# The fp16 convolutions of two layers rearranged, and the Fourier tables made in the first stage

## What was changed

- `conv16_phase` loads the first 96 and the last 32 partitions separately, with rows aligned, 9 rows instead of 10, so that each normalising pass is one instruction on 128 partitions. In layer 1 a second load (`realign`) puts the last 32 partitions' rows back for the residual, and all 8 strips of a sample have buffers of their own.
- In layer 1 ScalarE makes the two 32-partition copies into `down_hi`, and VectorE evicts in two halves of 1024 columns. In layer 3 ScalarE evicts, and VectorE corrects the two edge columns and the first and last row.
- ScalarE normalises three strips ahead, VectorE copies two strips ahead; loops go by sample, with the aggregate of the statistics inside.
- Group scalars of layers 1 and 3, weights and the first strips' normalising share one block; the clears go to GpSimd. Only the lower border row of layer 3's input is still written.
- The Fourier tables are made in `x_stats` by GpSimd, ScalarE and TensorE. The tile statistics there are combined by vector operations on whole tensors in place of 256 aggregate instructions.

```diff
+        with ExitStack() as tables:
+            row_m = tables.enter_context(nc.sbuf_tensor("row_m", [P, 2, 2, 2, W], FP16))
+            col_m = tables.enter_context(nc.sbuf_tensor("col_m", [P, 2, 2, 3, W], FP16))
+            with ExitStack() as tiles:
+                tile_scale = tiles.enter_context(nc.sbuf_tensor("tile_scale", [P, B, PAIRS * TC], FP32))
+                tile_bias = tiles.enter_context(nc.sbuf_tensor("tile_bias", [P, B, PAIRS * TC], FP32))
+                x_stats(nc, B, t, keep, tile_scale, tile_bias, row_m, col_m)
+                conv_phase(nc, B, t, keep, "l0", t["xr"], dram["x1"], (t["w0"],), COL_B0, tile_scale, tile_bias)
+            conv16_phase(nc, B, t, keep, "l1", dram["x1"], dram["x2"], (t["w1"],), None)
+            group_scalars(nc, B, keep, 1, COL_B1)
+            fourier_phase(nc, B, t, keep, row_m, col_m, dram["x2"], dram["both"], dram["x3"])
         conv16_phase(nc, B, t, keep, "l3", dram["x3"], dram["h"], (t["w3_p"], t["w3_d"]), COL_DWB)
         sample_phase(nc, B, t, keep, dram["x3"], dram["h"], t["out"])
-def x_stats(nc, B, t, keep, tile_scale, tile_bias):
+def x_stats(nc, B, t, keep, tile_scale, tile_bias, row_m, col_m):
...
+            link = Chain(dve, chain)
+            dve.wait_ge(const_in, 48)
+            alpha = keep["cols"][:, COL_ALPHA:COL_ALPHA + 1]
...
-            for b in range(B):
-                for n in range(NTILE):
-                    ins = nc.vector.bn_aggr(tile_stats[:, b, n, :],
-                                            raw_stats[:, 2 * (b * PAIRS + n // TC):2 * (b * PAIRS + n // TC) + 2, n % TC, :])
-            link(ins)
-            mu, var = tile_stats[:, :, :, 0], tile_stats[:, :, :, 1]
+            entries = raw_stats[:, :, :, :].rearrange("p (n s) c (e v) -> p n s (c e) v", s=2, v=3)
+            part = float(TW * GS // 2)
+            mu, var = tile_mean[:, :, :], tile_var[:, :, :]
+            flat_mu, flat_var = (x.rearrange("p b n -> p (b n)") for x in (mu, var))
+            pairs = lambda x: x.rearrange("p n (c e) -> p (n c) e", e=2)
+            link(nc.vector.tensor_tensor(over[:, :, :], entries[:, :, 0, :, 1], entries[:, :, 1, :, 1], ALU.add))
+            link(nc.vector.reduce_sum(flat_mu, pairs(over[:, :, :]), axis=AX.X))
+            link(nc.vector.tensor_scalar(flat_mu, flat_mu, 0.25, None, ALU.mult))
+            centre = flat_mu.rearrange("p (n c) -> p n c", c=TC).unsqueeze(3).to_broadcast([P, B * PAIRS, TC, 2])
+            for s in range(2):
+                link(nc.vector.tensor_tensor(dev[:, :, s, :].rearrange("p n (c e) -> p n c e", e=2),
+                                             entries[:, :, s, :, 1].rearrange("p n (c e) -> p n c e", e=2), centre,
+                                             ALU.subtract))
+            flat_dev = dev[:, :, :, :].rearrange("p n s c -> p (n s c)")
+            link(nc.vector.tensor_tensor(flat_dev, flat_dev, flat_dev, ALU.mult))
+            link(nc.vector.scalar_tensor_tensor(flat_dev, raw_stats[:, :, :, :].rearrange("p n c (e v) -> p (n c e) v", v=3)[:, :, 2],
+                                                1.0 / part, flat_dev, ALU.mult, ALU.add))
+            link(nc.vector.tensor_tensor(over[:, :, :], dev[:, :, 0, :], dev[:, :, 1, :], ALU.add))
+            link(nc.vector.reduce_sum(flat_var, pairs(over[:, :, :]), axis=AX.X))
+            link(nc.vector.tensor_scalar(flat_var, flat_var, 0.25, None, ALU.mult))
...
+        @block.gpsimd
+        def _(pool):
+            link = Chain(pool, table)
+            pool.wait_ge(chain, reached["alpha"])
+            pool.wait_ge(dft_in, 32)
+            link(nc.gpsimd.tensor_scalar(ph[:, :], nsq[:, :], float(np.pi), None, ALU.mult))
+            link(nc.gpsimd.tensor_scalar(ph[:, 0:NPH - 2], ph[:, 0:NPH - 2], col(7), 1.0 / W, ALU.mult, ALU.mult))
+            link(nc.gpsimd.tensor_scalar(ph[:, NPH - 2:NPH], ph[:, NPH - 2:NPH], col(9), 1.0 / W, ALU.mult, ALU.mult))
...
+            for v in range(2):
+                for kk in range(4):
+                    for im in range(2):
+                        link(nc.gpsimd.tensor_scalar(chirped[:, v, kk, im, :], dft[:, v, kk, :], c2[:, im, kk % 2:kk % 2 + 1],
+                                                     None, ALU.mult))
...
+            for part, whole in ((row_m, row_f), (col_m, col_f)):
+                link(nc.gpsimd.tensor_scalar(whole[:, :, :, :], whole[:, :, :, :], UP, None, ALU.mult))
+                link(nc.gpsimd.tensor_copy(part[:, 0, :, :, :], whole[:, :, :, :]))
+                link(nc.gpsimd.tensor_tensor(part[:, 1, :, :, :], whole[:, :, :, :], part[:, 0, :, :, :], ALU.subtract))
...
-        if padded is not None:
-            @block.sync
-            def _(sp):
-                sp.wait_ge(mean_ready, padded_turn + 1)
-                for g in (0, G + 1):
-                    sp.dma_start(padded[:, :, g, :].rearrange("b p w -> p b w"), rows[:, :, :]).then_inc(rows_out, 16)
-                sp.wait_ge(rows_out, 32 * (padded_turn + 1))
...
+            def load(b, s):
+                k, r = s % LB, s % RB
+                for first, last, above in ((0, 3 * C, 0), (3 * C, P, 1)):
+                    skip = 1 if above and s == 0 else 0
+                    count = UP_ROWS - (1 if (s == 0 and above) or (s == STRIPS - 1 and not above) else 0)
+                    at = 1 + s * GS - above + skip
+                    sp.dma_start(raw[r][first:last, skip:skip + count, :], src[bass.ds(b, 1), first:last, at:at + count, :]
+                                 .rearrange("a p g w -> (a p) g w")).then_inc(loaded[k], 16)
+            def realign(b, s):
+                sp.dma_start(raw[s % RB][3 * C:P, 0:GS, :], src[bass.ds(b, 1), 3 * C:P, 1 + s * GS:1 + (s + 1) * GS, :]
+                             .rearrange("a p g w -> (a p) g w")).then_inc(old_loaded[s % LB], 16)
...
+            def body(b, last):
+                after = None if last else sp.snap(b + 1)
+                for s in range(STRIPS):
+                    n = b * STRIPS + s
+                    s5, later = (s + LB + 1) % STRIPS, (s + LB + 1) // STRIPS
+                    s1, next_ = (s + 1) % STRIPS, (s + 1) // STRIPS
+                    if not (last and (later if fused else next_)):
+                        sp.wait_ge(up_done, n * 2 + (N0 * 2 + 4))
+                    if not (last and later):
+                        load(after if later else b, s5)
+                    if not fused and not (last and next_):
+                        realign(after if next_ else b, s1)
+                    if fused:
+                        sp.wait_ge(fixed, n + 1)
+                    else:
+                        sp.wait_ge(taken[s % 2], b * STRIPS + (s // 2 * 2 + 3))
+                    store(b, s)
...
+            def normalise(b, s, n, u2):
+                k = s % LB
+                act.wait_ge(loaded[k], (b * 2 + (Z * 2 + s // LB + 1)) * 32)
+                act.wait_ge(tile_done[k % 2], u2 + (Z * STRIPS + 3))
+                act.wait_ge(lo_done, n + (N0 + 1))
+                act.sem_inc(act_passed, 1)
+                for out in (inside(up_hi[k][:, :]), exact[k % 2][:, :, :]):
+                    nc.scalar.activation(out, raw[s % RB][:, :, :], ACT.Identity, bias=n_bias[:, bass.ds(b, 1)],
+                                         scale=n_scale[:, bass.ds(b, 1)]).then_inc(up_done, 1)
+            def shift_hi(s, n):
+                k = s % LB
+                act.wait_ge(whole_hi, n + (N0 + 1))
+                for part in (slice(0, C), slice(3 * C, P)):
+                    ins = nc.scalar.activation(down_hi[k][part, :], up_hi[k][part, PW:PW + ROWS], ACT.Identity)
+                ins.then_inc(shifted_hi, 1)
+            def evict(b, s):
+                h = s % 2
+                act.wait_ge(stored[h], (b * (STRIPS // 2) + (Z * (STRIPS // 2) + s // 2)) * 16 + 1)
+                act.wait_ge(stat_w, b * STRIPS + (N0 + s - 1))
+                for j in range(2):
+                    act.wait_ge(tile_done[h], b * STRIPS + (Z * STRIPS + s // 2 * 2 + 6 + j))
+                    nc.scalar.activation(res[h][:, j * 1024:(j + 1) * 1024],
+                                         ps[:, h, 2 * j:2 * j + 2, :].rearrange("p j n -> p (j n)"), ACT.Identity,
+                                         bias=size[:, 6:7], scale=size[:, 4:5]).then_inc(taken[h], 1)
+            def body(b, last):
+                after = None if last else act.snap(b + 1)
+                for s in range(STRIPS):
+                    n, s3, later = ahead(b, s, 3)
+                    if not (last and later):
+                        normalise(after if later else b, s3, n, b * STRIPS + (s + 3) // 2 * 2)
+                    n, s2, later = ahead(b, s, 2)
+                    if not fused and not (last and later):
+                        shift_hi(s2, n)
+                    if fused:
+                        evict(b, s)
+            act.wait_ge(norm_ready, was_ready + 1)
+            act.wait_ge(cleared, (was_ready + 1) * 2 * LB)
+            for s in range(3):
```

(217 more changed lines are left out.)

331 lines of the change are left out of this document (143 added, 188 removed).

## The computation

```python
# layer 0
x = x + _L0_conv_ref(_gn(x), ...)   # norm of 16 tiles of 64x64 over the batch, PReLU, 3x3 convolution inside each tile
# layer 1
x = x + _L1_conv_ref(_gn(x), W, b)  # 3x3 convolution, 32 to 32 channels
# layer 2
x = x + _L2_conv_ref(_gn(x), alpha, w)  # 2-d fractional Fourier transform, modulus and angle mixed over channels
# layer 3
x = x + _L3_conv_ref(_gn(x), ...)   # 1x1 projection, depthwise 3x3, batch norm, gelu, two offsets, bilinear sampling

def _gn(v, G=16, eps=1e-5):
    g = v.reshape(B_, G, C_ // G, H_, W_)
    m = jnp.mean(g, axis=(2, 3, 4), keepdims=True)
    s = jnp.var(g, axis=(2, 3, 4), keepdims=True)
    return ((g - m) / jnp.sqrt(s + eps)).reshape(v.shape)
```

## Baseline

| | |
|---|---|
| median of 3 runs | 11187.13 us |
| profiled execution, its own time / span | 11190.34 / 11188.2 us |
| busy: TensorE, VectorE, ScalarE, GpSimd | 9206.5 (82%), 9461.2 (85%), 7809.1 (70%), 4962.5 us (44%) |
| mean granted TensorE clock | 0.938 of full speed |
| GpSimd's `up_lo` of one strip | 4.41 us |

### Profiler output for the unedited kernel

One profiled execution on the slowest core, in us unless ns is written; L12 is line 12 of the kernel. 1 busy time (PEld: TensorE's weight loads), 2 busy tenths in 40 slices (PEclk: granted clock), 3 DMA queues, 4 the chain that ended last, 5 costly groups with the idle time before them and its releaser, 6 DMA issues. The chain is left out here.

```text
span 11188.2 us, 143599 instructions
## 1 busy us (share of the span) xinstructions
PE 9206.5 (82%) x47174; PEld 3900.1 (35%) x47174; DVE 9461.2 (85%) x10783; ACT 7809.1 (70%) x5262; POOL 4962.5 (44%) x1540
## 2 busy tenths in 40 slices
PE   0499996888869999999999999996688876666666
PEld 0133332444424444444444444442344432222222
DVE  9777777999957888888888888885799988888888
ACT  0477776999847777777777777773699975555555
POOL 0377774444412222222222222220344449999998
PEclk9999998999989999999999999997899997777777
DMA  9566665666624666666666666666566668777776
GB/s 376 217 229 230 230 230 188 242 243 239 231 63 116 209 207 209 209 209 209 208 209 209 209 209 210 209 210 231 217 241 244 239 229 286 273 272 274 275 273 229
DMA packets 776600, 2528.62 MB, mean 226 GB/s; under 512 B 62064, under 2 KB 464880, under 8 KB 596208
## 3 DMA queue, kind: packets, MB, share of 16 engines
q1 hardware_dynamic: 776560, 2528.15, 65.9%
HBM read 1579.99 MB, written 947.91 MB: 226 GB/s over the span
## 5 line engine op out<-in xcount | busy, mean ns | idle before, releaser
L1336 PE MATMUL ft_psb<-ft_col_m,ft_zh 128*128 128x512 f16 x8192 | 2436.5, 379 | 0.0
L748 POOL TENSOR_TENSOR l_up_lo<-l_exact,l_up_hi 128x2304 f16<-128x2304 f32 x256 | 1129.4, 4412 | 1744.2 <-ACT l_exact L736 1744.2
L1064 PE MATMUL sp_ps<-sp_h,sp_woff 128*128 128x512 f32 x2048 | 1229.8, 756 | 746.0 <-DVE sp_res L1120 737.1
L1394 POOL CAST ft_xh<-ft_raw 128x2048 f16<-128x2048 f32 x128 | 241.9, 1890 | 3537.5 <-DVE ft_raw L1491 3537.5
L775 PE MATMUL l_ps<-l_up_hi,l_w_hi 128*64 128x512 f16 x3072 | 1192.1, 388 | 446.8 <-DVE l_down_lo L846 445.5
L1336 PE MATMUL ft_psb<-ft_col_m,ft_zl 128*128 128x512 f16 x4096 | 1552.4, 379 | 0.0
L522 PE MATMUL l_ps<-l_pad,l_wt 128*64 128x512 f32 x6144 | 1321.6, 593 | 37.8 <-POOL l_pad L423 37.8
L736 ACT ACTIVATE l_up_hi<-l_raw,l_n_bias,l_n_scale 96x2304 f16<-96x2304 f32 (+1 forms) x512 | 1182.0, 2309 | 196.0 <-DMA l_raw<-x_dram 120.6
L1325 PE MATMUL ft_psa<-ft_row_m,ft_xh 128*128 128x512 f16 x4096 | 1223.5, 380 | 81.9 <-POOL ft_xl L1396 42.5
L1485 DVE SCALAR_TENSOR_TENSOR ft_zl<-ft_psa,ft_zh 128x1024 f16<-128x1024 f32 x512 | 624.2, 1219 | 690.1 <-ACT ft_zh L1406 690.1
L775 PE MATMUL l_ps<-l_down_hi,l_w_hi 128*64 128x512 f16 x3072 | 1192.8, 388 | 0.0
(11 more groups left out here) (262 smaller groups left out, 20887.1 us busy)
## 6 DMA issues: line engine op xcount, KB each, us to landing
l_raw<-x_dram SPq DMA_DIRECT2D x256, 1280.0 KB, 7.3
x_dram<-l_res SPq DMA_DIRECT2D x256, 1024.0 KB, 4.8
ft_pair<-both_dram SPq DMA_DIRECT2D x256, 1024.0 KB, 7.8
l_raw<-in_xr SPq DMA_DIRECT2D x128, 1280.0 KB, 7.2
xs_raw<-in_xr SPq DMA_DIRECT2D x128, 1024.0 KB, 4.8
ft_raw<-x_dram SPq DMA_DIRECT2D x512, 256.0 KB, 8.3
both_dram<-ft_mg SPq DMA_DIRECT2D x512, 256.0 KB, 7.1
both_dram<-ft_an SPq DMA_DIRECT2D x512, 256.0 KB, 3.3
```

The source lines that it names most:

```text
L748: nc.gpsimd.tensor_tensor(inside(up_lo[k][:, :]), exact[k % 2][:, :, :], inside(up_hi[k][:, :]), ALU.subtract).then_inc(lo_done, 1)
L1064: ins = nc.tensor.matmul(ps[:, half, a, j, :], woff[:, a, :], hb[k][:, at:at + 512], start=True, stop=True)
L1336: ins = nc.tensor.matmul(ps_b[:, i % 2, pc, :], z[i][:, wc, im * W + pc * P:im * W + (pc + 1) * P], col_m[:, half, wc, 1 - im:3 - im, :].r ...
L1394: nc.gpsimd.tensor_copy(xh[k][:, :, :, :], raw[k][:, :, :, :]).then_inc(xh_ready, 1)
```

## On the chip

The edit cost 1.7% of the run time.

The kernel after takes 11379.25 us (median of 4 runs) against 11187.27 us before: a ratio of 1.0173, 95% interval 1.0160 to 1.0186. It became 192 us slower; 479 us less had been forecast.

A forecast was written before the change was run, and what follows sets the result against it. ScalarE was to bound layer 1's strips and TensorE layer 3's; savings of 120 + 222 + 70 + 25 + 28 + 14 = 479 us gave 10708 us, 8 times in 10 between 10630 and 10800.

The forecast's parts named there:

- VectorE's load: In both convolution loops, VectorE's work per strip was to fall to about 8 us in layer 1 and 7 in layer 3.
- Strips loaded and normalised three ahead should hide the rest.: In both convolution loops, working three strips ahead was to hide what remained beyond the engine that sets the strip.
- 120 and 222 us less: Savings forecast for the convolution loops of layer 1 (about 120 us) and layer 3 (222 us).
- The rival that the prediction named: Both loops: new handshakes put normalising, GpSimd's difference and VectorE's copies in series, 11.8 us per strip, 11560 us; slower given 0.03.
- Two normalising passes: Both loops: ScalarE's four passes per strip, 2.31 us each, become two on 128 partitions, 4.6 us for 9.2.
- ScalarE's copies: Layer 1's loop: ScalarE takes over two 32-partition copies of 2064 elements per strip, about 2.07 us each.
- ScalarE sets layer 1's strip: Layer 1's loop: ScalarE's work, 8.8 us, bounds each strip at 8.8 to 8.9 us, about 120 us less.
- TensorE sets the strip: Layer 3's loop: TensorE bounds each strip at 8.0 us without gaps, at most 8.15; 1030 us, 222 less.
- Around the loops: Serial stretches outside the loops; ahead of the Fourier stage, moved aggregates and earlier table making were to save 70 us.
- Layer 1's setup: The 69 us before layer 1's loop was to lose row stores and clears, say 25 us.
- layer 3's end: The aggregate of the statistics at the end of layer 3 was to save another 14 us.
- Layer 3's setup: The setup before layer 3's loop was to become some 28 us shorter.

## Review

### Why the prediction was wrong

**Main cause.** In the new order GpSimd subtracts one strip while VectorE copies another, and the two shut each other out. Before, VectorE's 1536 fp16 copies took at most 0.70 us; 79 of them overlapped a GpSimd difference, by 0.06 us at most. After, 218 of 1280 copies begin while a difference of 4.4 us runs; they take up to 4.9 us and all end 0.54 to 0.56 us after it. This adds some 350 us to VectorE in layer 1 and 430 in layer 3. VectorE becomes busy for 1360 of 1407 and 1378 of 1418 us and sets the strip at 11.0 us. With one wait added, so that GpSimd starts a strip only after the copies of the one before, the kernel took 10847 us where the change as made takes 11379 and the kernel before 11187. With GpSimd's difference cut to one row of nine, which leaves out the low half of the other rows, it took 10652 us. With a second difference added to the kernel before, on unused tiles, the copies reached 4.9 us there too and the whole took 12779 us.

The Trainium skill, "SBUF — State Buffer", section "Who interferes with whom", has VectorE and GpSimd share one pair of SBUF ports: a VectorE instruction in a two-port mode or a GpSimd instruction holds it to its end, and the later one "fully blocks". No trace shows the ports or the mode of a copy, but the times agree: a copy that starts 0.31 us after GpSimd lasts 4.78 us. By the same section a VectorE instruction outside the two-port modes with at most one SBUF input does not contend. The times fit that too: in the kernel before, 472 evictions from PSUM and 1007 statistics began while a difference ran and took 0.74 to 0.75 and 0.67 to 0.70 us as always, and with the wait added 158 evictions of 1024 columns did, at 1.27 to 1.29 us, while an fp32 addition with two SBUF inputs went from 0.42 to 4.6 us.

**The step that failed.** The prediction put VectorE's load at about 8 us per strip in layer 1 and 7 in layer 3, below ScalarE's and TensorE's, and left the waits at nothing: "Strips loaded and normalised three ahead should hide the rest." This priced a copy at 0.69 us, a time measured where copies and GpSimd's difference hardly overlapped, and applied it to an order whose point is that they overlap. VectorE's load came out at 10.6 and 10.8 us per strip. Instead of 120 and 222 us less, the loops took 158 and 161 us more, first matmul to last statistics.

**The rival that the prediction named** was a chain of normalising, difference and copies in series at 11.8 us per strip. Its price came near the 11.0 measured, but its mechanism did not act: VectorE waited only 19 us in all for GpSimd's results, and a further wait made the loops faster.

**Right, when the collision is taken away.** Two normalising passes of 2.31 us do replace four. ScalarE's copies took 1.92 us for 2.07 forecast, its evictions 1.20 for 1.02. With the wait added, ScalarE sets layer 1's strip as forecast, at 8.4 us for 8.8: it was busy for 1047 of 1076 us and waited for 14. In layer 3 TensorE sets the strip once GpSimd's difference is cut to one row: 1007 us, for 1030 forecast. That run took 10652 us as a whole, for 10708 forecast. But no run that does all the work comes that near: with the whole difference, kept apart from the copies by the wait, layer 3 took 1221 us. GpSimd waited 652 us for the copies there; whether another order would reach 1030 stays open.

**Around the loops.** From layer 1's last statistic to VectorE's first `ft_zl` of the Fourier stage the time fell from 106 to 35 us, 71 less for 70 forecast: GpSimd made the tables beside the first stage's statistics, and layer 0's first matmul came at 430.7 us for 431.5. Layer 1's setup lost 23 us (25 forecast), layer 3's end 14 (14). Layer 3's setup lost 12 for 28 forecast: the same collision acts there, as this timeline of VectorE after the change shows (start us, us).

```profile
7928.72 3.99 DVE L997 COPY l_m<-stats 128x16 f32<-128x16 f32 x1 [0.53 <-PEq L1414]
...
7951.79 4.31 DVE L1057 CAST l_ind_wb<-l_ind_w 32x128 bf16<-32x128 f32 x1
7956.13 4.38 DVE L1058 TENSOR_TENSOR l_ind_r<-l_ind_w,l_ind_wb 32x128 f32<-32x128 f32 x1
7960.55 0.22 DVE L1059 COPY l_ind_w<-l_ind_r 32x128 f32<-32x128 f32 x1
```

The 16-column copy runs into GpSimd's clears, the 32-partition instructions into its first differences; in the kernel before they took 0.2 to 0.3 us. The sum, 158 + 161 - 71 - 23 - 12 - 14, is 199; 192 were measured, and the other 7 us less were not traced.

### What to carry to other kernels

A duration from a trace holds for the neighbours that it had there: before letting VectorE run ahead of GpSimd, look whether its copies ever ran beside a GpSimd instruction, and if not, price one at up to GpSimd's whole instruction. A group whose median stays and whose maximum jumps may be waiting for another engine while the trace books it as busy; compare the ends. Here the trace before the change held the sign, in a small group (min/median/max):

```profile
L871 DVE TENSOR_SCALAR l_all_stats<-l_sst x256: 177/179/2395, 1839.1 to 9180.9; 128x24 f32 x124, 128x24 f32<-128x24 f32 x4
```

67 of these 256 instructions took over 0.3 us, and each of the 67 ended 0.03 to 0.04 us after a difference of GpSimd. The cure can be one wait more, as here, where it turned 1.7% slower into 3.0% faster.

### What the runs showed that was not expected

- VectorE's stalls are in no list of waits. Its busy time in layer 1 rose by 160 us while it did less.
- During GpSimd's clears a 16-column copy of VectorE took 2.0 to 4.0 us, while subtractions, multiplications and additions of two SBUF tensors stayed at 0.17 to 0.18 us; beside GpSimd's difference, which also reads SBUF, such instructions took 4.4 to 4.6 us.
- With the wait added, layer 1's loop has a DMA share of 0.97 at 289 GB/s, where before it was 0.64 at 237. ScalarE waited for only 14 us in that loop and VectorE for 16 us on loads, so the nearly full queues did not set the strip. The loads take more DMA time per byte than the single load did, 0.34 of the share per 100 GB/s for 0.27. Layer 3, whose loads are split in 96 and 32 partitions but not repeated, shows 0.34 as well (0.77 at 226 GB/s), so the second load of layer 1 is not needed for it.
- TensorE's granted clock, a mean over the loop, was 0.98 of full speed in the loops before, with TensorE busy for 84 and 83% of the time, and 0.90 and 0.92 after the change, with 81 and 79%. In layer 3 it was 0.99 at 99% with GpSimd's difference cut to one row, but 0.96 at 87% with the wait added, so the busy share alone does not order it.
